# Depthwise-convolution bands read out of on-chip strips in long pieces, and x turned with 128 rows

## The chip, the cores and the metric

One Trainium2 chip with 8 cores. The same program runs on all eight; the metric is the device time, in microseconds, of the slowest core. Five cores hold three images each; the sixteenth image is worked on by the other three cores, whose output is the same.

## The reference

The input x is 16 images of 192 channels and 32x32 pixels, float32. Cut to what matters:

```
w_sym = (w + rot90(w) + rot180(w) + rot270(w)) / 4          # 7x7 per channel
x  = x + depthwise_conv7x7(layernorm_over_channels(x), w_sym)
t  = tokens of x                                            # (pixel, channel)
h  = quantize_groupwise(layernorm(t) @ sign(W1 - mean)^T + b1)   # 192 -> 768
h  = gelu(h)
t  = t + quantize_groupwise(h @ sign(W2 - mean)^T + b2)          # 768 -> 192
out = t turned back to images
```

The quantization takes the largest absolute value over a group of three images, which is why a core holds one group: both quantizations are a barrier in the core.

## The kernel before, in words

A core's three images are stacked as 105 rows (three times 32 image rows and 3 rows of zeros), called R. The work is written out by hand for every engine; the order is that of the program text, and semaphores join the engines.

**Turning x (lines 884 to 907).** x lands as `NATL` (128 channels as partitions) and `NATU` (the other 64). For each of 16 steps j TensorE turns two image columns: two transposes from NATL (`turn_first`, line 886) and two from NATU (`turn_last`, line 890), with 105 columns of x as the stationary operand. ScalarE copies each step from PSUM to `X` (`bring`, line 392), VectorE takes the sums for the normalization (line 585). Steps 0 to 7 use the eight PSUM banks; steps 8 to 15 each wait for a bank, with three filler matmuls ahead.

**The kernel's strips.** VectorE adds the four rotations of the 7x7 weights (lines 567 to 577; line 571 is the scaling) and writes a high and a low float16 part into `KQ`, 96 partitions with two channels each, in which every tap row is padded with zeros to KTAP = 70 numbers. ScalarE's queue stores KQ to device memory as `kz_d` (line 387), one strip of 560 numbers per channel.

**The bands.** The convolution is done by TensorE as a product with banded matrices. The 192 channels are 12 units (k = 0 to 11) of 16 channels. The band of a unit is a tile of 128 partitions: four blocks of 32 partitions, one block per channel of a group of four; partition l of a block holds the channel's strip read with a start that is 2 numbers later for each l. Line 269 loads one block with one DMA of SyncE's queue: 32 partitions, 8 pieces of RUN = 484 numbers (968 bytes) each, out of `kz_d`. So there are 4 DMAs to a unit and 48 in all. Half of a block's places (the other c of two) stays zero. There are four slots for bands: three in the tile `area`, the fourth in `late`. They are zeroed once (lines 298, 306 by GpSimd, 552 and 578 by VectorE, semaphores `blank`). From unit 4 on, SyncE waits at line 265 until the convolution of the unit four before has ended. After unit 1's bands the same queue issues the four loads of the second part's weights (lines 273 and 275).

**The convolution (lines 958 to 980).** For unit k TensorE waits for the unit's four DMAs, then does 56 matmuls (line 932), in between the transposes of unit k + 2 (line 919). ScalarE (line 423) and VectorE (line 640) bring the turned columns to `XT` as high and low parts. VectorE adds the result to X (lines 651, 654).

**After it.** Statistics, transposes to tokens, first product (line 1030), quantization barrier, GELU, second product (lines 1070, 1074), second barrier, final sum and the stores: `out<-XT` reads 128 partitions of SBUF (line 279), `out<-xn_words` reads 64 partitions (line 282).

Of the kernel before, what the change touches and what calls it, by code (L numbers as in the profile page):

```python
# [77 lines left out]
def build(nc, x, cw, w1, b1, w2, b2, gain, out):  # L78
    ctx = ExitStack()
    with ctx:  # L80
        def sb(name, shape, dt=F32):
            return ctx.enter_context(nc.sbuf_tensor(name, shape, dt))

        def sem(name):
            return ctx.enter_context(nc.semaphore(name))

        kz_d = nc.dram_tensor("kz_d", (C, STRIP), F16).ap()

# [5 lines left out]
        OUTU = xn_words[0:C1, 0:B * PIX].rearrange("p (b h w) -> p b h w", b=B, h=H)  # L94


        BW = UG * CG * RUN // 2
        AREA = (SLOTS - 1) * BW + 2 * R * W + GROUPS * (3 * C + HID)
        area = sb("area", [P, AREA])
        TTW, HIW = 4 * 3 * NT // 2, HIR * MT * NT // 2  # L100
        late = sb("late", [P, TTW + HIW])
        BANDF = [area[:, i * BW:(i + 1) * BW] for i in range(SLOTS - 1)] + [late[:, 0:BW]]
        BAND = [f.bitcast(F16).rearrange("p (q c n) -> p q c n", q=2 * UG, c=PC) for f in BANDF]
        at = (SLOTS - 1) * BW
        NATL = area[:, at:at + R * W].rearrange("p (n w) -> p n w", w=W)
        NATU = area[0:C1, at + R * W:at + 2 * R * W].rearrange("p (n w) -> p n w", w=W)
        between = area[:, at:at + 2 * R * W].rearrange("p (b n) -> p b n", b=2 * B)[:, :, H * W:]
        fold1 = area[:, at:at + GROUPS * 3 * C // 2].rearrange("p (g n) -> p g n", g=GROUPS)
        fold2 = area[:, at + GROUPS * 3 * C // 2:at + GROUPS * (3 * C + HID) // 2].rearrange("p (g n) -> p g n", g=GROUPS)
        at += 2 * R * W  # L110
        w1w = area[:, at:at + GROUPS * 3 * C].rearrange("p (g n) -> p g n", g=GROUPS)
        at += GROUPS * 3 * C
        w2w = area[:, at:at + GROUPS * HID].rearrange("p (g n) -> p g n", g=GROUPS)
# [6 lines left out]
        at = NCH * MT * NT  # L120
# [6 lines left out]
        XT = sb("XT", [P, NU * UG, 2, XROW], F16)  # L127
# [13 lines left out]
        identf = sb("identf", [P, P])  # L141
# [4 lines left out]
        KQ = sb("KQ", [C // 2, 2, KS + 1, HP, 2], F16)  # L146
        b1s = sb("b1s", [P, MT])
        b2s = sb("b2s", [P, 2])
        gains = sb("gains", [P, 1])
        eps = sb("eps", [P, 2])  # L150
        ST = sb("ST", [R, W, 6])
        SB = sb("SB", [R, W, 6])
        DF = sb("DF", [R, W])
# [11 lines left out]
        bank = [psum[:, i * 512:(i + 1) * 512] for i in range(8)]  # L165
# [13 lines left out]
        top = [gs[:, k:k + 1] for k in range(2)]  # L179

        consts = sem("consts"); rims = sem("rims"); pads = sem("pads"); blank = [sem(f"blank{i}") for i in range(SLOTS)]; ld_k = sem("ld_k"); ker_step = sem("ker_step")
        kq_zero = sem("kq_zero"); st_ker = sem("st_ker"); ld_x = [sem(f"ld_x{i}") for i in range(2)]; ld_b = sem("ld_b"); ld_w = sem("ld_w")
        tr1 = sem("tr1"); ev_x = sem("ev_x"); bn = sem("bn"); mom = sem("mom"); vsum = sem("vsum"); var = sem("var")
        sd = sem("sd"); rs = sem("rs"); nm = sem("nm"); xnA = sem("xnA"); xnP = sem("xnP"); xnV = sem("xnV")
        ld_band = [sem(f"ld_band{i}") for i in range(SLOTS)]
# [16 lines left out]

        def band_source(k, c):

            return bass.AP(tensor=kz_d.tensor, offset=(k * UC + c) * STRIP,
                           ap=[[2, W], [PC * STRIP, 2 * UG], [1, RUN]])

        def piece(q):

# [41 lines left out]
        @block.sync  # L251
        def _(sp):
            for b in range(B):
                sp.dma_start(NATL[:, b * HP:b * HP + H, :], x[b, 0:P].rearrange("c (h w) -> c h w", h=H)).then_inc(ld_x[0], 16)
            for b in range(B):
                sp.dma_start(NATU[:, b * HP:b * HP + H, :], x[b, P:C].rearrange("c (h w) -> c h w", h=H)).then_inc(ld_x[1], 16)

            f1 = w1[0:GROUPS * 3 * RP1, :].rearrange("(g p r) c -> p g (r c)", g=GROUPS, r=3)
            f2 = w2[0:GROUPS * RP2, :].rearrange("(g p) f -> p g f", g=GROUPS)
            sp.wait_ge(st_ker, 16)  # L260
            for k in range(NU):
                if k < SLOTS:
                    sp.wait_ge(blank[k], 1)
                else:
                    sp.wait_ge(conv, 2 * (k - SLOTS + 1))
                for i in range(CG):
                    c = i % PC
                    dst = BANDF[k % SLOTS][i * W:(i + 1) * W].bitcast(F16).rearrange("p (q c n) -> p q c n", q=2 * UG, c=PC)
                    sp.dma_start(dst[:, :, c, :], band_source(k, c)).then_inc(ld_band[k % SLOTS], 16)  # L269
                if k == 1:  # L270
                    sp.wait_ge(ld_x[1], 16 * B)
                    for rp in (slice(0, RP1 // 16 * 16), slice(RP1 // 16 * 16, RP1)):
                        sp.dma_start(w1w[rp], f1[rp]).then_inc(ld_w, 16)
                    for rp in (slice(0, RP2 // 16 * 16), slice(RP2 // 16 * 16, RP2)):
                        sp.dma_start(w2w[rp], f2[rp]).then_inc(ld_w, 16)
            for b in range(B):
                for i, (a, z) in enumerate(FINAL[b]):
                    sp.wait_ge(finL, sum(len(f) for f in FINAL[:b]) + i + 1)
                    sp.dma_start(out[b, 0:P, a * W:z * W], OUTL[:, b, a:z].rearrange("p h w -> p (h w)")).then_inc(st_out, 16)
                sp.wait_ge(finV, b + 1)  # L280
                sp.wait_ge(finP, b + 1)
                sp.dma_start(out[b, P:C], OUTU[:, b].rearrange("p h w -> p (h w)")).then_inc(st_out, 16)
            sp.wait_ge(st_out, 16 * (B + sum(len(f) for f in FINAL)))

        @block.gpsimd
        def _(pool):
# [6 lines left out]
            pool.wait_ge(consts, 1)  # L293
            diagonal(identf[:, :])
            pool.memset(eps[:, 0:1], 1e-6 / (XSC * XSC)).then_inc(consts, 1)
            pool.memset(eps[:, 1:2], 1e-5 / (XSC * XSC)).then_inc(consts, 1)
            pool.memset(between, 0.0).then_inc(rims, 1)
            pool.memset(BANDF[0], 0.0).then_inc(blank[0], 1)  # L298
            pool.memset(ident[:, :], 0.0).then_inc(consts, 1)
            pool.wait_ge(consts, 5)  # L300
            diagonal(ident[:, :])
            pool.memset(ones[:, :], 1.0).then_inc(consts, 1)  # L302
            whole = XT[:, :, :, :].rearrange("p g l n -> p (g l) n")
            pool.memset(whole[:, :, 0:R].rearrange("p g (b h) -> p g b h", b=B)[:, :, :, 0:PAD], 0.0).then_inc(pads, 1)
            pool.memset(whole[:, :, R:], 0.0).then_inc(pads, 1)
# [3 lines left out]
            t, df, sm, vr = piece(0)  # L309
# [24 lines left out]
            n = 0  # L334
# [40 lines left out]
        def _(act):  # L375
# [7 lines left out]
            for e in range(2):  # L383
                act.dma_start(b2s[e * C1:(e + 1) * C1, 1:2], b2[P:C].rearrange("(p o) -> p o", o=1)).then_inc(ld_b, 16)
            act.dma_start(gains[:, :], gain).then_inc(ld_b, 16)
            act.wait_ge(ker_step, 9)
            act.dma_start(kz_d.rearrange("(p s) n -> p (s n)", s=2), KQ[:, :, :, :, :].rearrange("p s a t l -> p (s a t l)")) \
                .then_inc(st_ker, 16)

            def bring(j):  # L390
                act.wait_ge(tr1, j + 1)
# [36 lines left out]
            n = GROUPS * 3 * RP1  # L428
# [18 lines left out]
            for k in range(NU):  # L447
# [7 lines left out]
                for i in range(*SIGNS.get(k, (0, 0))):  # L455
# [3 lines left out]
                    else:  # L459
                        q = i - GROUPS  # L460
# [88 lines left out]
        def _(dve):  # L549
            v = nc.vector  # L550
# [13 lines left out]
            n = 0  # L564
# [10 lines left out]
            v.tensor_copy(taps[0], kacc[:, :, :, :]).then_inc(ker_step, 1)  # L575
            dve.wait_ge(ker_step, 8)
            v.tensor_tensor(out=taps[1], in0=kacc[:, :, :, :], in1=taps[0], op=ALU.subtract).then_inc(ker_step, 1)
            v.memset(BANDF[2], 0.0).then_inc(blank[2], 1)
            v.memset(wsum[:, :], 0.0).then_inc(bias_step, 1)


# [293 lines left out]
        def _(pe):  # L875
# [7 lines left out]

            def turn_first(j):
                for i in range(2):
                    t.transpose(bank[j % 8][0:R, i * C:i * C + P], NATL[:, :, 2 * j + i], identf[:, :])  # L886

            def turn_last(j):
                for i in range(2):
                    last = t.transpose(bank[j % 8][0:R, i * C + P:(i + 1) * C], NATU[:, :, 2 * j + i], identf[0:C1, 0:C1])  # L890
                last.then_inc(tr1, 1)

            pe.wait_ge(consts, 6)
            keep_busy(7, ident, P, BUSY_START, 2 * C)
            pe.wait_ge(rims, 1)
            pe.wait_ge(ld_x[0], 16 * B)
            for j in range(8):
                turn_first(j)
# [24 lines left out]
            def convolve(k, g):  # L923


                for pair in range(2):
                    if g == 0:
                        pe.wait_ge(xlo, 2 * k + pair + 1)
                    q = 2 * g + pair
                    o = sums[k % 2][:, q * P:(q + 1) * P].rearrange("p (c n) -> p c n", c=PC)  # L930
                    for a in range(KS):
                        last = t.matmul(o, XT[:, k * UG + g, pair, a:a + R], BAND[k % SLOTS][:, q, :, a * KTAP:a * KTAP + 2 * W],  # L932
                                        start=(a == 0), stop=(a == KS - 1))
                return last

# [189 lines left out]
```

## Time and profile before

| | |
|---|---|
| median of 3 runs | 194.03 us (193.76 to 194.37) |
| the profiled execution's own time | 194.06 us |
| its span, slowest core (core 6) | 192.2 us; the cores lie between 189.0 and 192.2 |
| granted TensorE clock, mean | 0.904 to 0.927 of full |
| TensorE matmuls busy | 153.6 us, 80% |
| VectorE busy | 145.2 us, 76% |
| ScalarE busy | 109.1 us, 57% |
| GpSimd busy | 59.2 us, 31% |
| moved by DMA | 18.29 MB |

The span is the time from a core's first to its last instruction; the execution's own time is 1.9 us longer. Busy shares are means over stages with different limits: the stage of the convolution is about the time from 38 to 93 us, the two products come after it, the stores last. In the groups of instructions the idle time stands behind the bar, with what ended it. The chain of waits goes back from the last instruction to what released each step.

### The profile page before, as it was taken

Reading aid. Unit: us, or ns where it says so; the run is one execution under the profiler, and the core shown is the slowest. Engines: PE = TensorE matmul, PEld = TensorE weight load, DVE = VectorE, ACT = ScalarE, POOL = GpSimd, SP = SyncE. Lnnn points to the kernel's source line nnn. Section 1 sums busy time; section 2 is a strip of 40 time slices with the busy share of each in tenths; the row PEclk is TensorE's granted clock in tenths of the full one; section 3 lists DMA queues with packets and bytes.
Section 4 is the critical chain, followed back from the end, with each engine's and each line's share of the span. In section 5 each row is a group of like instructions: output and inputs, shape, how many; then the busy total and the mean of one; then the engine's idle time right before and its main releaser. Section 6 shows DMA issues by size and latency. Waiting matters only on the chain.

```text
span 192.2 us, 3930 instructions; the slowest of 8 cores (189.0 to 192.2 us)
## 1 busy us (share of the span) xinstructions
PE 153.6 (80%) x1588; PEld 120.9 (63%) x1588; DVE 145.2 (76%) x314; ACT 109.1 (57%) x179; POOL 59.2 (31%) x84
## 2 busy tenths in 40 slices
PE   0599995889997677888989999997999999992000
PEld 0599773889997677888946766753846666561000
DVE  6589762747756555789869989899599999716993
ACT  3004436952221165789685998888999988323100
POOL 8950245799910000000308693000000000000940
PEclk9999555799999999999999999999999999998555
DMA  5883999996899999991000000000000000000446
GB/s 127 238 158 102 205 202 137 176 204 137 135 213 206 206 207 205 210 205 21 5 0 0 3 0 0 0 3 0 0 0 3 2 0 3 2 0 0 136 160 194
DMA packets 16504, 18.29 MB, mean 95 GB/s; under 512 B 2377, under 2 KB 14793, under 8 KB 16486
## 3 DMA queue, kind: packets, MB, share of 16 engines
q1 hardware_dynamic: 15030, 17.79, 46.6%
q10 hardware_dynamic: 1456, 0.26, 1.0%
q8 instruction: 12, 0.20, 0.5%
q14 instruction: 6, 0.05, 0.1%
HBM read 15.47 MB, written 2.57 MB: 94 GB/s over the span
## 4 chain that ended last, share of the span: by engine, by line
PE 55%; DVE 14%; DMA 12%; ACT 7%; SPq 4%; POOL 3%; DVEq 2%; issue 1%; POOLq 0%
DMA late<-kz_d 12%; PE psum L1030 11%; PE psum L1070 11%; PE psum L932 10%; PE psum L1074 6%; PE psum L882 5%; PE psum L890 4%; SPq L269 4%; PE psum L886 4%; DVE xn_words L871 3%; ACT XT L495 3%; DVE XT L868 2%; ACT xn_words L409 2%; DVE am L761 2%; POOL area L298 2%; DVEq L80 2%
## 5 line engine op out<-in xcount | busy, mean ns | idle before, releaser
L932 PE MATMUL psum<-area,XT 128*105 128x128 f16 x504 | 31.3, 218 | 6.1 <-DMA area<-kz_d 5.2
L932 PEld LDWEIGHTS psum<-area,XT 128*105 128x105 f16 x504 | 29.7, 126 | 7.1 <-DMA area<-kz_d 5.8
L423 ACT ACTIVATE XT<-psum 64x384 f16<-64x384 f32 x24 | 11.8, 493 | 26.9 <-PE psum L919 26.6
L640 DVE TENSOR_TENSOR XT<-psum,XT 64x384 f16<-64x384 f32 x24 | 13.4, 560 | 16.6 <-ACT XT L423 16.2
L371 POOL TENSOR_TENSOR xn_words<-area,XT 64x512 f32<-64x512 f32 x3 | 7.4, 2490 | 60.3 <-ACT area L546 60.3
L485 ACT ACTIVATE area<-psum,b1s 128x768 f32<-128x768 f32 x24 | 21.6, 902 | 5.0 <-PE psum L1030 4.1
L882 PE MATMUL psum<-ident 128*128 128x128 f16 x148 | 15.2, 277 | 9.3 <-POOL ones L302 7.0
L761 DVE TENSOR_REDUCE am<-area 128x1 f32<-128x1536 f32 (+2 forms) x14 | 20.9, 1513 | 1.0 <-ACT area L485 0.9
L523 ACT ACTIVATE area<-area,gm 128x768 f32<-128x768 f32 x24 | 20.6, 930 | 0.4 <-DVE gm L808 0.4
L392 ACT ACTIVATE X<-psum 105x384 f32<-105x384 f32 x16 | 7.1, 501 | 21.5 <-PE psum L890 21.5
L882 PEld LDWEIGHTS psum<-ident 128*128 128x128 f16 x148 | 12.7, 126 | 10.3 <-POOL ident L288 7.0
L363 POOL TENSOR_SCALAR xn_words<-X,VR,SM 105x192 f32<-105x192 f32 x24 | 14.1, 692 | 9.9 <-DVE xn_words L744 8.1
L822 DVE TENSOR_TENSOR area<-area,late 128x768 f16<-128x768 f32 x16 | 16.0, 1055 | 0.1
L1030 PE MATMUL psum<-late,W1A 128*128 128x384 f16 x48 | 15.7, 327 | 0.3 <-DVE late L753 0.2
L1030 PE MATMUL psum<-late,W1Q 128*128 128x384 f16 x48 | 15.6, 326 | 0.0
L1030 PE MATMUL psum<-late,W1M 128*128 128x384 f16 x48 | 15.6, 326 | 0.0
L341 POOL TENSOR_TENSOR area<-area 51x1440 f32<-51x1440 f32 (+7 forms) x8 | 14.8, 1851 | 1.7 <-DVE xn_words L615 1.2
L1070 PE MATMUL psum<-area,W2F 128*128 128x384 f32 x32 | 12.4, 509 | 0.0
L348 POOL TENSOR_TENSOR ST<-ST 105x32 f32<-105x32 f32 x1 | 0.3, 292 | 37.8 <-DVE ST L676 37.8
L932 PE MATMUL psum<-late,XT 128*105 128x128 f16 x168 | 10.3, 218 | 1.7 <-DMA late<-kz_d 1.7
L932 PEld LDWEIGHTS psum<-late,XT 128*105 128x105 f16 x168 | 9.8, 126 | 1.9 <-DMA late<-kz_d 1.9
L817 DVE CAST late<-area 128x768 f16<-128x768 f32 x16 | 8.4, 561 | 2.6 <-ACT area L523 2.5
(153 smaller groups left out, 330.9 us busy)
## 6 DMA issues: line engine op xcount, KB each, us to landing
area<-kz_d SPq DMA_DIRECT2D x36, 242.0 KB, 10.1
late<-kz_d SPq DMA_DIRECT2D x12, 242.0 KB, 10.9
area<-x SPq DMA_DIRECT2D x3, 512.0 KB, 7.7
out<-XT SPq DMA_DIRECT2D x2, 512.0 KB, 2.8
area<-x SPq DMA_DIRECT2D x3, 256.0 KB, 10.3
out<-xn_words SPq DMA_DIRECT2D x3, 256.0 KB, 2.9
area<-w SPq DMA_DIRECT2D x1, 540.0 KB
area<-w SPq DMA_DIRECT2D x1, 480.0 KB
```

The source lines that it names most:

```text
L341: pool.tensor_tensor(out=f[0:rp, :, 0:width], in0=src[0:rp, :, 0:width], in1=src[0:rp, :, width:2 * width], op=ALU.add).then_inc(fold, 1)
L363: last = pool.tensor_scalar(XN[:, w, :], X[:, w, :], VR[:, w:w + 1], SM[:, w:w + 1], ALU.mult, ALU.add)
L423: act.activation(halves(k, pair, 0), turned4(k, pair), ACT.Copy).then_inc(xhi, 1)
L485: act.activation(Y2[s][:, m], m1p[c % 2], ACT.Identity, bias=b1s[:, m:m + 1], scale=1.0).then_inc(ev1, 1)
L523: act.activation(y, y, ACT.Gelu, scale=gm[:, 5:6]).then_inc(gelu, 1)
L640: v.tensor_tensor(out=halves(k, pair, 1), in0=turned4(k, pair), in1=halves(k, pair, 0), op=ALU.subtract) \
L761: v.tensor_reduce(am[:, i:i + 1], Y2[s][:, m0:m1], AX.XYZ, ALU.max, apply_absolute_value=True).then_inc(amx, 1)
L822: v.tensor_tensor(out=YL[u][:, m, :], in0=Y[u][:, m, :], in1=HI[:, u % HIR, m, :], op=ALU.subtract) \
L882: t.matmul(bank[on][:, at:at + n], m[:, 0:P], m[:, 0:n], start=True, stop=True)
L932: last = t.matmul(o, XT[:, k * UG + g, pair, a:a + R], BAND[k % SLOTS][:, q, :, a * KTAP:a * KTAP + 2 * W], start=(a == 0), stop=(a == KS ...
L1030: last = t.matmul(m1p[c % 2][:, h], wt[:, m * P:(m + 1) * P], TT[:, (2 * s + h) % 4, n, :], start=(n == 0), stop=(n == 2))
L1070: return t.matmul(m2a[u % 2], w[:, 0:P], src, start=first, stop=last)
```

## The change

The strips are laid out in device memory anew: `kz_d` has two rows, one for each c; in a row the strips of 96 channels follow each other, KCH = 490 numbers each. Two DMAs store them (the second writes the last 70 zeros of each row). SyncE then loads them into a new tile `SK` of SBUF: 24 partitions, of which partition c * 12 + k holds the 8 strips that the four-channel groups of unit k take for c. A band DMA now reads out of one partition of SK, 32 overlapping windows of RUN = 3914 numbers (7828 bytes) that begin 2 numbers apart, and writes one piece into each of 32 partitions. A unit's four DMAs read partition k, 12 + k, k, 12 + k of SK. The matmuls' band operand has another address order and the same values.

With it go other edits: the transposes of x take 128 columns of x and write 128 rows of PSUM, of which 105 are used, with NATU and NATL laid so that the reading goes on into defined data; GpSimd waits for the finished KQ before it zeroes the margins of XT and the fourth slot; the third slot is zeroed by ScalarE (a copy of a zero over 7840 numbers) and no longer by VectorE.

```diff
-STRIP = (KS + 1) * KTAP
-RUN = (KS - 1) * KTAP + 2 * W
+KCH = KS * KTAP
+KALL = C // 2 * KCH + KTAP
+RUN = 2 * UG * KCH - KTAP + 2 * W
+SKW = (2 * UG * KCH + KTAP) // 2
...
-        kz_d = nc.dram_tensor("kz_d", (C, STRIP), F16).ap()
+        kz_d = nc.dram_tensor("kz_d", (PC, KALL), F16).ap()
...
-        BW = UG * CG * RUN // 2
+        BW = UG * CG * KCH // 2
...
+        late = sb("late", [P, BW + SKW])
+        SK = late[0:2 * NU, BW:BW + SKW].bitcast(F16)
...
         def band_source(k, c):
-            return bass.AP(tensor=kz_d.tensor, offset=(k * UC + c) * STRIP,
-                           ap=[[2, W], [PC * STRIP, 2 * UG], [1, RUN]])
+            return bass.AP(tensor=SK.tensor, offset=SK.offset + (c * NU + k) * 2 * (BW + SKW), ap=[[2 * (BW + SKW), 1], [2, W], [1, RUN]])
...
-            sp.wait_ge(st_ker, 16)
+            sp.wait_ge(st_ker, 32)
+            for c in range(PC):
+                sp.dma_start(SK[c * NU:(c + 1) * NU], bass.AP(tensor=kz_d.tensor, offset=c * KALL, ap=[[2 * UG * KCH, NU], [1, 2 * SKW]])) \
+                    .then_inc(ld_sk, 16)
+            sp.wait_ge(ld_sk, 16 * PC)
...
-                    dst = BANDF[k % SLOTS][i * W:(i + 1) * W].bitcast(F16).rearrange("p (q c n) -> p q c n", q=2 * UG, c=PC)
-                    sp.dma_start(dst[:, :, c, :], band_source(k, c)).then_inc(ld_band[k % SLOTS], 16)
+                    sp.dma_start(BAND[k % SLOTS][i * W:(i + 1) * W, c, 0:RUN], band_source(k, c)).then_inc(ld_band[k % SLOTS], 16)
...
+            pool.memset(eps[:, 2:3], 0.0).then_inc(kq_zero, 1)
...
+            pool.wait_ge(ker_step, 9)
             whole = XT[:, :, :, :].rearrange("p g l n -> p (g l) n")
...
+            act.wait_ge(kq_zero, 2)
+            act.dma_start(kz_d[:, 0:KALL - KTAP].rearrange("s (p n) -> p s n", n=KCH),
+                          KQ[:, :, 0:KS, :, :].rearrange("p s a t l -> p s (a t l)")).then_inc(st_ker, 16)
+            act.dma_start(kz_d[:, KALL - KTAP:].rearrange("(o s) n -> o s n", o=1),
+                          KQ[0:1, :, KS, :, :].rearrange("p s t l -> p s (t l)")).then_inc(st_ker, 16)
+            act.activation(BAND[2][:, :, :].rearrange("p c n -> p (c n)"), eps[:, 2:3].broadcast_to([P, 2 * BW]), ACT.Copy) \
+                .then_inc(blank[2], 1)
...
-            v.memset(BANDF[2], 0.0).then_inc(blank[2], 1)
...
-                    t.transpose(bank[j % 8][0:R, i * C:i * C + P], NATL[:, :, 2 * j + i], identf[:, :])
+                    t.transpose(bank[j % 8][:, i * C:i * C + P], NATL[:, :, 2 * j + i], identf[:, :])
...
-                        last = t.matmul(o, XT[:, k * UG + g, pair, a:a + R], BAND[k % SLOTS][:, q, :, a * KTAP:a * KTAP + 2 * W],
+                        last = t.matmul(o, XT[:, k * UG + g, pair, a:a + R], BAND[k % SLOTS][:, :, q * KCH + a * KTAP:q * KCH + a * KTAP + 2 * W],
```

## Rows read from the trace of the kernel before

**Rows 1.** The page: the span in 40 slices of 4.8 us.

```profile
PEclk9999555799999999999999999999999999998555
DMA  5883999996899999991000000000000000000446
GB/s 127 238 158 102 205 202 137 176 204 137 135 213 206 206 207 205 210 205 21 5 0 0 3 0 0 0 3 0 0 0 3 2 0 3 2 0 0 136 160 194
```

**Rows 2.** The chain that ended last, in time: start, us, what.

```profile
40.36 1.89 PE psum L932 x28
...
58.30 12.15 DMA late<-kz_d
...
78.14 11.04 DMA late<-kz_d
89.18 0.04 issue
89.22 3.35 PE psum L932 x56
92.57 0.49 PE psum L946 x15
```

**Rows 3.** Groups of instructions: the convolution's matmuls.

```profile
L932 PE MATMUL psum<-area,XT 128*105 128x128 f16 x504 | 31.3, 218 | 6.1 <-DMA area<-kz_d 5.2
L932 PE MATMUL psum<-late,XT 128*105 128x128 f16 x168 | 10.3, 218 | 1.7 <-DMA late<-kz_d 1.7
```

**Rows 4.** Windows: length, five engines' busy us, clock, DMA share, GB/s.

```profile
60.00:85.00 25.00, 19.89 (x335) 19.15 (x336) 14.99 (x38) 12.81 (x20) 0.00 (x0) 1.00 1.12 207
```

**Rows 5.** DMA issues: KB of each, us from issue to landing.

```profile
area<-kz_d SPq DMA_DIRECT2D x36, 242.0 KB, 10.1
area<-w SPq DMA_DIRECT2D x1, 540.0 KB
area<-w SPq DMA_DIRECT2D x1, 480.0 KB
kz_d<-KQ ACTq DMA_DIRECT2D x1, 210.0 KB, 2.8
area<-w SPq DMA_DIRECT2D x1, 90.0 KB
area<-w SPq DMA_DIRECT2D x1, 33.8 KB
```

**Rows 6.** Timeline of the last stores: when SyncE's queue issued them.

```profile
180.86 0.52 SPq L282 DMA_DIRECT2D out<-xn_words  x1
183.78 0.33 SPq L279 DMA_DIRECT2D out<-XT  x1
187.88 0.33 SPq L279 DMA_DIRECT2D out<-XT  x1
```

**Rows 7.** Windows of 0.3 us in these stores, columns as in rows 4.

```profile
182.20:182.50 0.30, 0.00 (x0) 0.00 (x0) 0.30 (x1) 0.00 (x0) 0.30 (x1) 0.50 1.02 218
185.00:185.30 0.30, 0.00 (x0) 0.00 (x0) 0.30 (x1) 0.00 (x0) 0.00 (x0) 0.50 1.06 437
189.00:189.30 0.30, 0.00 (x0) 0.00 (x0) 0.00 (x0) 0.00 (x0) 0.00 (x0) 0.50 1.03 423
```

**Rows 8.** Timeline of the start: the strips' path.

```profile
8.19 4.21 DVE L571 TENSOR_SCALAR kacc<-kacc 96x98 f32<-96x98 f32 x1
9.01 3.32 POOL L306 MEMSET late<- 128x3872 f32 x1
13.06 0.34 ACTq L387 DMA_DIRECT2D kz_d<-KQ  x1
15.84 4.34 SPq L269 DMA_DIRECT2D area<-kz_d  x8
```

**Rows 9.** Groups, shapes apart: weight loads of the turns (105 columns; 128 columns).

```profile
L886 PEld LDWEIGHTS psum<-identf,area 128*105 128x105 f32 x32 | 6.8, 283 | 0.2 <-issue 0.2
L989 PEld LDWEIGHTS psum<-identf,X 105*128 105x128 f32 x32 | 3.0, 140 | 1.6 <-ACT area L485 1.4 <-ACT W2F L442 0.2
```

**Rows 10.** Timeline: the first eight steps' turns, and ScalarE's first copies.

```profile
11.78 3.04 PEld L886 LDWEIGHTS psum<-identf,area 128*105 128x105 f32 x16 [0.17 <-issue]
16.89 3.16 ACT L392 ACTIVATE X<-psum 105x384 f32<-105x384 f32 x8 [14.13 <-PE psum L890]
```

**Rows 11.** Groups: three ScalarE shapes.

```profile
L485 ACT ACTIVATE area<-psum,b1s 128x768 f32<-128x768 f32 x24 | 21.6, 902 | 5.0 <-PE psum L1030 4.1
L480 ACT ACTIVATE late<-psum 128x384 f16<-128x384 f32 x8 | 3.9, 490 | 0.0
L435 ACT ACTIVATE W1A<-psum 128x765 f16<-128x765 f16 x1 | 1.5, 1480 | 0.0
```

**Rows 12.** Windows around the end of TensorE's work, columns as in rows 4.

```profile
176.00:177.00 1.00, 0.00 (x0) 0.00 (x0) 0.90 (x5) 0.38 (x1) 0.00 (x0) 0.72 0.00 0
177.00:178.00 1.00, 0.00 (x0) 0.00 (x0) 1.00 (x2) 1.00 (x3) 0.51 (x1) 0.50 0.00 0
```

More of the change, by code:

```diff
@@ L94, in build @@
         OUTU = xn_words[0:C1, 0:B * PIX].rearrange("p (b h w) -> p b h w", b=B, h=H)
-        BW = UG * CG * RUN // 2
-        AREA = (SLOTS - 1) * BW + 2 * R * W + GROUPS * (3 * C + HID)
+        BW = UG * CG * KCH // 2
+        AREA = (SLOTS - 1) * BW + (R + P) * W + GROUPS * (3 * C + HID)
         area = sb("area", [P, AREA])
         TTW, HIW = 4 * 3 * NT // 2, HIR * MT * NT // 2
-        late = sb("late", [P, TTW + HIW])
+        late = sb("late", [P, BW + SKW])
+        SK = late[0:2 * NU, BW:BW + SKW].bitcast(F16)
         BANDF = [area[:, i * BW:(i + 1) * BW] for i in range(SLOTS - 1)] + [late[:, 0:BW]]
-        BAND = [f.bitcast(F16).rearrange("p (q c n) -> p q c n", q=2 * UG, c=PC) for f in BANDF]
+        BAND = [f.bitcast(F16).rearrange("p (c n) -> p c n", c=PC) for f in BANDF]
         at = (SLOTS - 1) * BW
-        NATL = area[:, at:at + R * W].rearrange("p (n w) -> p n w", w=W)
-        NATU = area[0:C1, at + R * W:at + 2 * R * W].rearrange("p (n w) -> p n w", w=W)
-        between = area[:, at:at + 2 * R * W].rearrange("p (b n) -> p b n", b=2 * B)[:, :, H * W:]
+        NATU = area[0:C1, at:at + P * W].rearrange("p (n w) -> p n w", w=W)
+        NATL = area[:, at + R * W:at + (R + P) * W].rearrange("p (n w) -> p n w", w=W)
+        between = [area[:, at:at + 2 * R * W].rearrange("p (b n) -> p b n", b=2 * B)[:, :, H * W:],
+                   area[:, at + 2 * R * W:at + (R + P) * W]]
         fold1 = area[:, at:at + GROUPS * 3 * C // 2].rearrange("p (g n) -> p g n", g=GROUPS)
         fold2 = area[:, at + GROUPS * 3 * C // 2:at + GROUPS * (3 * C + HID) // 2].rearrange("p (g n) -> p g n", g=GROUPS)
-        at += 2 * R * W
+        at += (R + P) * W
         w1w = area[:, at:at + GROUPS * 3 * C].rearrange("p (g n) -> p g n", g=GROUPS)
@@ L149, in build @@
         gains = sb("gains", [P, 1])
-        eps = sb("eps", [P, 2])
+        eps = sb("eps", [P, 3])
         ST = sb("ST", [R, W, 6])
@@ L181, in build @@
         consts = sem("consts"); rims = sem("rims"); pads = sem("pads"); blank = [sem(f"blank{i}") for i in range(SLOTS)]; ld_k = sem("ld_k"); ker_step = sem("ker_step")
-        kq_zero = sem("kq_zero"); st_ker = sem("st_ker"); ld_x = [sem(f"ld_x{i}") for i in range(2)]; ld_b = sem("ld_b"); ld_w = sem("ld_w")
+        kq_zero = sem("kq_zero"); st_ker = sem("st_ker"); ld_x = [sem(f"ld_x{i}") for i in range(2)]; ld_b = sem("ld_b"); ld_sk = sem("ld_sk"); ld_w = sem("ld_w")
         tr1 = sem("tr1"); ev_x = sem("ev_x"); bn = sem("bn"); mom = sem("mom"); vsum = sem("vsum"); var = sem("var")
@@ L295, in _ @@
             pool.memset(eps[:, 0:1], 1e-6 / (XSC * XSC)).then_inc(consts, 1)
+            pool.memset(eps[:, 2:3], 0.0).then_inc(kq_zero, 1)
             pool.memset(eps[:, 1:2], 1e-5 / (XSC * XSC)).then_inc(consts, 1)
-            pool.memset(between, 0.0).then_inc(rims, 1)
+            for rim in between:
+                pool.memset(rim, 0.0).then_inc(rims, 1)
             pool.memset(BANDF[0], 0.0).then_inc(blank[0], 1)
@@ L386, in _ @@
             act.wait_ge(ker_step, 9)
-            act.dma_start(kz_d.rearrange("(p s) n -> p (s n)", s=2), KQ[:, :, :, :, :].rearrange("p s a t l -> p (s a t l)")) \
-                .then_inc(st_ker, 16)
+            act.wait_ge(kq_zero, 2)
[5 more added lines that the diff above has]
+                .then_inc(blank[2], 1)
             def bring(j):
@@ L885, in turn_first @@
                 for i in range(2):
-                    t.transpose(bank[j % 8][0:R, i * C:i * C + P], NATL[:, :, 2 * j + i], identf[:, :])
+                    t.transpose(bank[j % 8][:, i * C:i * C + P], NATL[:, :, 2 * j + i], identf[:, :])
             def turn_last(j):
                 for i in range(2):
-                    last = t.transpose(bank[j % 8][0:R, i * C + P:(i + 1) * C], NATU[:, :, 2 * j + i], identf[0:C1, 0:C1])
+                    last = t.transpose(bank[j % 8][:, i * C + P:(i + 1) * C], NATU[:, :, 2 * j + i], identf[0:C1, 0:C1])
                 last.then_inc(tr1, 1)
@@ L894, in _ @@
             keep_busy(7, ident, P, BUSY_START, 2 * C)
-            pe.wait_ge(rims, 1)
+            pe.wait_ge(rims, 2)
             pe.wait_ge(ld_x[0], 16 * B)
```

## The prediction

> **What bounds the kernel now.** I read the slices first: the DMA engines are busy from the start to about 88 us and nearly idle from there until the stores [rows 1]. So whatever the change does to the bands acts before 88 us; the products and barriers behind are untouched. The chain of waits comes next: in the convolution it runs through band loads twice, 12.15 us and 11.04 us from issue to landing, and the last unit's 56 matmuls begin at 89.22 us, 0.04 us after such a landing [rows 2]. The groups say how much TensorE pays for it: idle before the convolution's matmuls is 6.1 + 1.7 = 7.8 us, of which 5.2 + 1.7 = 6.9 us is ended by a band's DMA [rows 3]. That is all that faster bands could give. From 60 to 85 us the DMAs run level at 207 GB/s [rows 4]: a stage bound by its transfers, if only just (TensorE is busy for 19.89 of the 25 us).
>
> **The bands' rate, the term that decides.** Today 48 DMAs of 242 KB (247,808 bytes) pass [rows 5]; afterwards 48 of 32 x 7828 = 250,496 bytes, 12.02 MB. The destination stays as it is: 32 partitions to a DMA. Eight times fewer and longer pieces can help little: 207 GB/s now against the 218 GB/s of the nearest plateau [rows 4, 7]. What is new is the source: each DMA, with all its engines, reads one partition of SBUF.
>
> No row shows a read of one partition, but the stores show what a read loses with fewer partitions. The store issued at 180.86 us reads 64 partitions and runs at 218 GB/s; those issued at 183.78 and 187.88 us read 128 partitions and run at 437 and 423 GB/s, with the DMA engines fully busy in both cases (share 1.02, 1.06, 1.03) [rows 6, 7]. Half the partitions, half the rate, to the digit: so SBUF is read through ways that belong to partitions, and the engines queue at them. If there are as many ways as DMA engines (16), one carries 437 / 16 = 27 GB/s. One partition then gives 27 GB/s at most, and the two partitions of a unit together 54.6 if they lie on different ways and both are always in use.
>
> Bounds from the rows alone: the lowest is a strict share per partition, 437 / 128 = 3.4 GB/s, or 6.8 for two, which would make 12.02 MB / 6.8 = 1770 us; the highest is no limit at the source, where the writes' 207 to 218 GB/s stay the bound. Their geometric middle is sqrt(3.4 x 207) = 26.5 GB/s for a partition, beside the 27 of one way. I take 27.
>
> The Trainium skill (SBUF — State Buffer, section on the DMA port swizzle) goes further down than these rows: eight partitions share one port, 4 partitions were measured at 27.6 GB/s, and bits 4 to 2 of the partition's number choose the port. The 218 and 437 GB/s agree. By its map partition k and partition 12 + k always lie on different ports; its figure alone would make the bands 12.02 MB / 55.2 = 218 us with both ports in use, 436 us with one at a time. It speaks against this change.
>
> Do both ways work at the same time? A ring takes its DMAs in order, c = 0, 1, 0, 1. All engines begin at the first way together. But an engine that finishes its two pieces a little early has the second way to itself, gets through many times faster, and comes back ahead of the rest: a small lead grows, and the engines should spread over both. I take 50 GB/s: 54.6 x 207 / 218 (what the bands reach of a plateau) is 51.8, less a little for moments in which one way is empty. The bands take 12.02 MB / 50 = 240 us, 20 us to a unit, against 12 x 4.8 = 57 us at today's rate.
>
> **When they start.** The scaling at line 571 lasts 4.21 us and ends as GpSimd's memset of the fourth slot ends (9.01 + 3.32 = 12.33) [rows 8]; I read it as held up by GpSimd. GpSimd now waits for KQ, so the store leaves about 3.8 us earlier, at 9.3 instead of 13.06. It takes 2.8 us [rows 5]; then two loads of SK at about the same, behind what is left of the loads of x on the same rings. 9.3 + 2.8 + 2.8 and half a microsecond of issue is 15.4; with x in the way I take 16.5 (bounds 15 and 20), against 15.84 now [rows 8].
>
> **Behind the first two units** stand the weight loads, 540 + 480 + 90 + 33.8 KB = 1.17 MB, 5.7 us at 207 GB/s [rows 4, 5]. They need none of the two ways, so part of them runs beside bands of engines that are ahead: 3 us (0 to 5.7).
>
> **The sum.** 16.5 + 240 + 3, and 1 us until the last is seen: the last unit's matmuls begin at 260.5. From there the work is the old one: 192.2 - 89.22 = 103.0 us to the end of the span [rows 2]. TensorE comes cold: it now stands for over 15 us before each unit. After its work at 175 us the granted clock went from 0.72 to 0.50 within two microseconds (the lower level, 1.2 GHz) [rows 12], while the convolution now has 1.00 [rows 4]. The last unit's 3.35 us of matmuls [rows 2] at half the clock cost up to 3.35 more; with the small turns behind it I add 3 (0 to 7). Span 366.5; with the 1.9 us that this execution has around its 192.2 (own time 194.06, against the median's 194.03) 368.4. Forecast 368 us.
>
> **Edits that this covers.**
> - x with 128 rows: 64 transposes. A weight load of 105 columns took 283 ns on average over both clock levels and 3.04 / 16 = 190 ns at the full clock, one of 128 columns 140 ns [rows 9, 10]. At best 64 x 50 ns = 3.2 us less; if the load goes with its columns, 64 x 283 x 23 / 105 = 4.0 us more. I take 2 less, by the nearer row. The first unit's bands land at about 37 us, the second's at 57, and the convolution started at 40.36 [rows 2]: from unit 1 on it waits for bands either way, so nothing of this is seen. The Trainium skill (TensorE: Matmul & The Clock Gate, section on the weight-path perf modes) grants the fast load for 128 weights unless they are float32; these are float32, so by it the 4.0 us would come, and rival 2 below would end at 198 instead of 192. The trace disagrees with it, 140 against 190 ns.
> - ScalarE's zeroing, 7840 numbers: (902 - 490) / 384 = 1.07 ns a number makes 8.4 us, by the slowest shape 1480 / 765 = 1.93 ns makes 15 us [rows 11]. It starts at about 10.3 and ends at 18.7 (to 25.5), and the copies queue behind it; the first began at 16.89 [rows 10]. So 1.8 us (to 8.6) late for the turns, and SyncE's unit 2 waits for it; both lie under unit 0's and 1's bands, 16.5 to 57.
> - GpSimd's later zeroing of XT and of slot 3 ends at about 15, before either is wanted. VectorE loses a memset of 3.3 us in a stretch in which it waited.
>
> Uncovered, these come to about -2 + 1.8 = 0 (from -3 to +9).
>
> **Rivals.**
> 1. One way at a time. The rings stay in step, or one of the two is stuck behind the other's reads: 27.3 x 0.95 = 26 GB/s in all, 12.02 / 26 = 462 us. Sum 16.5 + 462 + 5.7 + 1 + 103.0 + 3 + 1.9 = 593 us. For it: in-order rings and an equal start. Against it: nothing holds a leader back, since a landing of 10.1 us at an issue every 1.2 us (242 KB at 207 GB/s) [rows 4, 5] shows eight DMAs in flight. The same time would come if such a DMA were dealt to one engine.
> 2. No limit at the source, the other side. Reads of one partition pass at the writes' rate, as the overlapping windows in device memory do now (207 GB/s). Then units 4 to 11, whose slots come free one by one, take 8 x 1.002 MB / 207 to 218 GB/s = 38.7 to 36.8 us against 38.3 now, the turns and zeroing give about 0: 194.1 - 1 - 1 (a start of the turns that GpSimd no longer delays) = 192 us. It decides from a rate of about 200 GB/s upwards: below that a unit's 1.002 MB takes over 5 us, and eight units cost more than the 38.3 us of now. Against it stand 218 and 437 GB/s in the stores: two partitions would have to give nearly all of what 64 gave.
> 3. Narrower than a way: a partition gives half of 27 or less, down to 3.4 GB/s. Above 593 us; 1.9 + 103 + 3 + 20 + 12.02 MB / 13.6 GB/s = 1010 us at a quarter of the forecast's rate.
>
> **How the numbers follow.** Forecast with its own range of 340 (16 + 220 at the full 54.6 GB/s, 103, 1.9) to 430: 0.60. Rival 1, with mixtures between it and the forecast (430 to 600): 0.22. Rival 2: 0.12. Rival 3: 0.06. The range of 340 to 600 leaves 0.18 out. Faster by over 0.3% (what a measurement of this kernel can tell from no change) comes from rival 2 alone, 0.09 of its 0.12; 0.02 of it within 0.3%, 0.01 slower; with the rest slower 0.89.
>
> **What would show it.** In the slices GB/s near 50 for 240 us with the DMA engines shown busy throughout; landings of tens of microseconds; idle time before line 932 of about 200 us, ended by bands; the clock at 0.50 in most of the convolution; line 571 under 1 us; weight loads of line 886 at 140 to 200 ns. Rival 1 shows 26 GB/s, rival 2 over 200. I am wrong in the main step if two partitions give above 60 GB/s, and in its size if below 45.

## The result, and the profile after

The kernel after takes 364.5 us (median of 4 runs, 362.37 to 367.86), the kernel before beside it 194.2 us: 1.8735 times as long, interval 1.8653 to 1.8817. The forecast was 368 us, and its own range 340 to 430. The profiled execution is the longest of the four, 367.86 us, with core 0 at 366.0 us and the other cores between 357.8 and 361.0; where a size matters the text reads core 5 (357.9 us).

The page after, to be laid beside [rows 1]; a slice is now 9.15 us:

```profile
PEclk9998576755658585655658565857599999999975
DMA  7697988998888998998889999999100000000025
GB/s 186 120 27 51 54 52 66 134 62 50 55 53 52 56 57 36 41 54 55 56 54 56 56 53 56 55 56 51 9 1 2 0 2 0 2 1 3 0 84 174
```

The DMA engines are as busy as before, at a quarter of the rate, and for 28 of these slices (256 us) in place of 18 of 4.8 us (86 us). Only the slice with the weight loads (134) stands out, since those come from device memory. The groups and the waits, against [rows 3]:

```profile
L945 PE MATMUL psum<-area,XT 128*105 128x128 f16 x504 | 46.9, 274 | 127.0 <-DMA area<-late 127.0
L945 PE MATMUL psum<-late,XT 128*105 128x128 f16 x168 | 16.1, 281 | 36.4 <-DMA late<-late 36.4
```

TensorE stands for 163.4 us before the same 672 matmuls, where it stood 7.8 us, and all of it is ended by a band's DMA. A matmul also takes 274 instead of 218 ns. The chain in time, against [rows 2]:

```profile
240.50 4.82 SPq L275
245.37 15.17 DMA late<-late
260.58 5.94 PE psum L945 x56
```

The last unit's matmuls begin at 260.58 us on core 0 and take 5.94 us at a mostly lower clock, 3.35 before. On core 5, windows of the stage (length, five engines' busy us, clock, DMA share, GB/s), against [rows 4]:

```profile
50.00:60.00 10.00, 0.75 (x14) 0.60 (x11) 1.65 (x3) 0.00 (x0) 0.00 (x0) 0.66 0.86 64
60.00:70.00 10.00, 5.86 (x60) 5.71 (x60) 2.50 (x4) 0.98 (x2) 0.00 (x0) 0.66 1.04 127
70.00:100.00 30.00, 6.49 (x60) 6.35 (x60) 2.50 (x4) 0.99 (x2) 14.63 (x8) 0.56 0.90 55
100.00:130.00 30.00, 12.01 (x120) 11.72 (x120) 3.69 (x7) 1.98 (x4) 0.00 (x0) 0.59 0.93 55
160.00:200.00 40.00, 14.53 (x149) 14.25 (x150) 5.00 (x8) 5.53 (x9) 0.00 (x0) 0.63 0.95 55
```

From 70 us on 55 GB/s, level: two times 27.5. The first two windows hold the weight loads. The start, core 0, against [rows 8]:

```profile
7.91 0.21 DVE L585 TENSOR_SCALAR kacc<-kacc 96x98 f32<-96x98 f32 x1
9.17 1.14 ACTq L399 DMA_DIRECT2D kz_d<-KQ  x1
16.01 0.74 SPq L265 DMA_DIRECT2D late<-kz_d  x2
33.07 0.74 PEld L932 LDWEIGHTS psum<-identf,xn_words 105*128 105x128 f32 x8 [1.28 <-issue]
```

The scaling of the 7x7 weights takes 0.21 us instead of 4.21, so the strips leave 4 us earlier; but SyncE can load SK only at 16.0, 6.8 us after the second store's issue. I read that as the stores sharing the engines with the loads of x. TensorE's first transpose of the convolution is at 33.1 us on core 0, 4.8 us earlier than on the same core before (37.93), and nothing comes of it, since the bands are later still.

### The profile page after: what moved, and what is told of

Its sections match the earlier page's. It is cut to its first block, busy times and chain, and to the rows that moved or that the text cites. A ratio compares the mean times of both kernels' runs of the same rounds, so it can differ in the third digit from the quotient of the medians.

```text
span 366.0 us, 3936 instructions; the slowest of 8 cores (357.8 to 366.0 us)
## 1 busy us (share of the span) xinstructions
PE 170.7 (47%) x1588; PEld 139.3 (38%) x1588; DVE 138.6 (38%) x313; ACT 115.5 (32%) x180; POOL 59.2 (16%) x86
## 4 chain that ended last, share of the span: by engine, by line
SPq 61%; PE 18%; DMA 9%; DVE 7%; ACT 2%; issue 1%; DVEq 1%; ACTq 0%
SPq L275 59%; PE psum L1043 6%; PE psum L1083 6%; DMA late<-late 4%; PE psum L1087 3%; DMA kz_d<-KQ 2%; PE psum L945 2%; SPq L279 2%; DMA kraw<-cw 2%; DVE xn_words L884 1%; ACT XT L509 1%; DVE XT L881 1%; DVE am L774 1%; DMA late<-kz_d 1%; SPq L281 1%
## 5 line engine op out<-in xcount | busy, mean ns | idle before, releaser
L945 PE MATMUL psum<-area,XT 128*105 128x128 f16 x504 | 46.9, 274 | 127.0 <-DMA area<-late 127.0
L945 PEld LDWEIGHTS psum<-area,XT 128*105 128x105 f16 x504 | 45.2, 177 | 128.2 <-DMA area<-late 128.2
L945 PE MATMUL psum<-late,XT 128*105 128x128 f16 x168 | 16.1, 281 | 36.4 <-DMA late<-late 36.4
L945 PEld LDWEIGHTS psum<-late,XT 128*105 128x105 f16 x168 | 15.6, 184 | 36.8 <-DMA late<-late 36.8
L664 DVE SCALAR_TENSOR_TENSOR X<-psum,X 105x512 f32<-105x512 f32 (+1 forms) x13 | 8.5, 651 | 29.3 <-PE psum L945 29.1
L895 PE MATMUL psum<-ident 128*128 128x128 f16 x148 | 13.8, 263 | 10.2 <-POOL ones L310 7.7
L372 POOL TENSOR_SCALAR xn_words<-X,VR,SM 105x192 f32<-105x192 f32 x24 | 13.9, 681 | 24.7 <-DVE xn_words L757 23.0
L895 PEld LDWEIGHTS psum<-ident 128*128 128x128 f16 x148 | 11.9, 121 | 10.8 <-POOL ident L294 7.7
L598 DVE BATCH_NORM_STATS2 ST<-X 105x6 f32<-105x192 f32 x32 | 8.7, 343 | 8.7 <-ACT X L406 8.7
## 6 DMA issues: line engine op xcount, KB each, us to landing
area<-late SPq DMA_DIRECT2D x36, 244.6 KB, 15.4
```

Of the source, the lines that this page charges most:

```text
L895: t.matmul(bank[on][:, at:at + n], m[:, 0:P], m[:, 0:n], start=True, stop=True)
```

## The experiments

**1. The source or the pieces?** The kernel after, the bands read from device memory in the same long pieces:

```diff
-            return bass.AP(tensor=SK.tensor, offset=SK.offset + (c * NU + k) * 2 * (BW + SKW), ap=[[2 * (BW + SKW), 1], [2, W], [1, RUN]])
+            return bass.AP(tensor=kz_d.tensor, offset=c * KALL + k * 2 * UG * KCH, ap=[[2, W], [1, RUN]])
```

> The kernel after, only that a band DMA reads its 7828-byte pieces from kz_d in device memory again (strips laid end to end as after); the load of SK is still made and waited for, nobody reads it. Source theory (one partition of SBUF is read through one way of 27 GB/s, two ways to a unit): the limit goes, the bands run at 207 to 218 GB/s. They start at 19.7 us as after; units 0 to 3 and the weights end at about 45, eight more units at 4.8 us end at about 83.5, against 89.2 before, so about 189 us (186 to 192). Rival, piece length (few long pieces, 2 to an engine, hold the engines up): about 55 GB/s stays, 360 us.

Measured: 193.22 us (190.85 to 201.29, 10 runs), 0.9898 of before (0.9846 to 0.995). The page, slices of 4.8 us:

```profile
GB/s 110 244 149 41 40 215 209 154 169 207 217 228 226 220 230 227 222 215 33 5 0 0 3 0 0 0 3 0 0 0 3 2 0 3 2 0 0 137 161 193
```

The limit is gone with the source alone; pieces of 7828 bytes even pass faster (220 to 230 in these slices) than those of 968 (205 to 210, [rows 1]). It gains 1% and not the expected 2.5%. This kernel still makes the detour through SK, and the two slices of 41 and 40 GB/s are that wait. The expectation had the start of the bands at 19.7 us; in the profiled execution seven cores begin at 17.5 to 19.6 us and end at 187.7 to 188.8, and the slowest core begins at 23.45 and ends at 192.3.

**2. A way that partitions share?** SK's two rows of a unit in partitions k and 32 + k; beside it a kernel in which all DMAs of a unit read partition k (it leaves out the strips of c = 1). This kernel and the others up to the end of experiment 4 ran once each.

```diff
-        SK = late[0:2 * NU, BW:BW + SKW].bitcast(F16)
+        SK = late[0:32 + NU, BW:BW + SKW].bitcast(F16)
...
-            return bass.AP(tensor=SK.tensor, offset=SK.offset + (c * NU + k) * 2 * (BW + SKW), ap=[[2 * (BW + SKW), 1], [2, W], [1, RUN]])
+            return bass.AP(tensor=SK.tensor, offset=SK.offset + (c * 32 + k) * 2 * (BW + SKW), ap=[[2 * (BW + SKW), 1], [2, W], [1, RUN]])
...
-                sp.dma_start(SK[c * NU:(c + 1) * NU], bass.AP(tensor=kz_d.tensor, offset=c * KALL, ap=[[2 * UG * KCH, NU], [1, 2 * SKW]])) \
+                sp.dma_start(SK[c * 32:c * 32 + NU], bass.AP(tensor=kz_d.tensor, offset=c * KALL, ap=[[2 * UG * KCH, NU], [1, 2 * SKW]])) \
```

> The kernel after, only that SK's two rows of a unit lie in partitions k and 32 + k instead of k and 12 + k. If the limit belongs to a way that partitions 32 apart share (the Trainium skill, SBUF - State Buffer, section on the DMA port swizzle, says that they do): 27.5 GB/s in all, bands 12.02 MB / 27.5 = 437 us instead of 219, about 580 us. If the limit belongs to a single partition, or to the engines: no change, 362 us.

> The kernel after, only that all four DMAs of a unit read partition k (the strips of c = 1 are left out, c = 0's are taken for them). Way theory: 27.5 GB/s, about 580 us, the same as with partitions k and 32 + k. Narrower-partition theory (a partition gives less than its way): slower than that kernel. Engine theory (55 GB/s is what 16 engines do with such pieces from any SBUF source): 362 us.

Measured: 568.05 and 564.89 us. A window of each, first of k and 32 + k, then of one partition:

```profile
150.00:400.00 250.00, 43.56 (x452) 42.53 (x452) 19.26 (x43) 14.41 (x24) 0.00 (x0) 0.55 0.97 28
```

```profile
150.00:400.00 250.00, 41.59 (x452) 40.56 (x452) 22.09 (x53) 17.31 (x27) 0.00 (x0) 0.57 0.97 28
```

28 GB/s in both. So the limit is not the partition's own but that of something which k and 32 + k share and k and 12 + k do not: the way of the forecast. A limit that 16 engines have with such pieces is excluded too, since it would have left 55 GB/s and 362 us.

**3. Two ways at once, and how far engines spread.** Four ways, with SK held twice (partitions k, 12 + k, 24 + k, 36 + k, one for each DMA of a unit):

```diff
-            return bass.AP(tensor=SK.tensor, offset=SK.offset + (c * NU + k) * 2 * (BW + SKW), ap=[[2 * (BW + SKW), 1], [2, W], [1, RUN]])
+            return bass.AP(tensor=SK.tensor, offset=SK.offset + (i * NU + k) * 2 * (BW + SKW), ap=[[2 * (BW + SKW), 1], [2, W], [1, RUN]])
...
-            for c in range(PC):
-                sp.dma_start(SK[c * NU:(c + 1) * NU], bass.AP(tensor=kz_d.tensor, offset=c * KALL, ap=[[2 * UG * KCH, NU], [1, 2 * SKW]])) \
+            for i in range(CG):
+                sp.dma_start(SK[i * NU:(i + 1) * NU], bass.AP(tensor=kz_d.tensor, offset=i % PC * KALL, ap=[[2 * UG * KCH, NU], [1, 2 * SKW]])) \
...
-                    sp.dma_start(BAND[k % SLOTS][i * W:(i + 1) * W, c, 0:RUN], band_source(k, c)).then_inc(ld_band[k % SLOTS], 16)
+                    sp.dma_start(BAND[k % SLOTS][i * W:(i + 1) * W, c, 0:RUN], band_source(k, i)).then_inc(ld_band[k % SLOTS], 16)
```

> The kernel after, only that SK is held twice: 48 partitions, and the four DMAs of a unit read partitions k, 12 + k, 24 + k, 36 + k. Way theory: four ways, 110 GB/s, bands 12.02 / 110 = 109 us; with start at 20.5, weights 5.7, the last landing, and the 103 us behind: 242 us (235 to 265, as engines must spread over four). If engines spread over two ways only by luck, less: up to 300. Engine theory: no change, 362 us.

Measured: 366.3 us, the same as after; my expectation of 242 us was wrong. If the four partitions lie on four ways, more ways in the queue are not more ways in use. No run shows by itself that k, 12 + k, 24 + k and 36 + k are four: were they only two ways, 366 us would follow as well. The new theory, that engines are spread over two neighbouring DMAs and no further, was put to the order of the DMAs:

```diff
-                for i in range(CG):
+                for i in (0, 2, 1, 3):
                     c = i % PC
```

> The kernel after, only the order of a unit's four DMAs changed: partitions k, k, 12 + k, 12 + k instead of k, 12 + k, k, 12 + k. Doubling the ways to four gained nothing, so the new theory is that the engines are spread over two neighbouring DMAs of the queue and no further. Then two neighbours share a way half of the time: between 27.5 and 55 GB/s, about 37 GB/s, bands 325 us, about 470 us in all (420 to 540). Rival (engines spread over three or more DMAs, and 55 GB/s is a bound of another kind): 362 us as after.

Measured: 452.72 us. The window from 100 to 300 us:

```profile
100.00:300.00 200.00, 47.00 (x487) 46.00 (x488) 20.52 (x43) 14.12 (x25) 7.28 (x4) 0.59 0.91 40
```

40 GB/s, where an order k, 12 + k, k, 12 + k has 55: with the same partitions, the same bytes and the same number of DMAs, the neighbours in the queue decide. This run does not depend on how many ways there are beyond two. With one DMA in flight at a time:

```diff
                     sp.dma_start(BAND[k % SLOTS][i * W:(i + 1) * W, c, 0:RUN], band_source(k, c)).then_inc(ld_band[k % SLOTS], 16)
+                    sp.wait_ge(ld_band[k % SLOTS], 16 * (CG * (k // SLOTS) + i + 1))
```

> The kernel after, but SyncE waits after each band DMA until it has landed, so that one is in flight. Way theory: a DMA alone takes 250,496 bytes / 28 GB/s = 9.0 us, and issue and landing add 1.5 to 2.5 us: 48 x 11 = 528 us, with 20 + 6 + 105 about 660 us. Rival (one DMA alone could have 55 GB/s): 48 x 6.5 = 312 us, 440 us.

Measured: 644.31 us; the DMA issues say of each band:

```profile
area<-late SPq DMA_DIRECT2D x36, 244.6 KB, 10.7
```

10.7 us for 250,496 bytes. At 28 GB/s the bytes alone take 8.9 us, which leaves 1.8 us for issue and landing; at 55 GB/s the rival of the expectation had 6.5 us. So a DMA alone gets one way's rate. Over all bands, the time that each piece of 7828 bytes took in the trace (all cores, ns) is:

```
                        least    5%   25%  median   75%   95%
k and 32 + k              296  2910  4461    4466  4472  4612
k, 12 + k (after)         294   296  1307    2214  2953  4325
four ways                 294   296  1096    2037  3035  4465
k, k, 12 + k, 12 + k      294   296  1232    3774  4467  4489
device memory, long       294   496   542     571   595   631
```

On one way the engines share evenly: half of the pieces take 4461 to 4472 ns, and 16 x 7828 bytes in 4466 ns are 28 GB/s. The shortest piece takes 294 ns; I read it as that of an engine that has a way to itself. With two ways in turn the times lie all over between the two, as they should if some engines run ahead. The trace does not say which engine moved a piece, so the leader himself is not seen.

What keeps it at two neighbours is not settled. Three rows speak of it, SyncE's issues (ns least, median, most) in the kernel after, core 5:

```profile
L275 SPq DMA_DIRECT2D area<-late x36: 507/4539/7914, 17.4 to 218.5; - x36
```

and with the source in device memory, core 5:

```profile
L275 SPq DMA_DIRECT2D area<-kz_d x36: 302/419/668, 18.4 to 68.1; - x36
```

and with the source in SBUF but one DMA in flight (the last run above):

```profile
L275 SPq DMA_DIRECT2D area<-late x36: 502/502/765, 20.9 to 483.8; - x36
```

In the kernel after the issue is held up, 4.54 us against 0.42, although the descriptors are as many. The source does not make it so, as the run with one DMA in flight has 0.50. The issue has the pace of the queue: a band at 55 GB/s takes 4.55 us, and on one way, at 8.9 us to a band, core 5's issues take 9.4 us in the median. So few DMAs are in flight (a landing of 15.4 us at an issue every 4.6 us is three), and the engines can't be spread over more than these. The kernel of experiment 1 had about nine (10.4 us at one every 1.1 us) without its queue being held up. Why SyncE is held after three DMAs in one kernel and not after nine in the other is open.

**4. Many ways within one DMA.** Each of the 32 destination partitions has a source partition of its own. The kernel leaves out the strips of units 2 to 11; the bytes moved stay.

```diff
-            return bass.AP(tensor=SK.tensor, offset=SK.offset + (c * NU + k) * 2 * (BW + SKW), ap=[[2 * (BW + SKW), 1], [2, W], [1, RUN]])
+            return SK[(k % 2 * PC + c) * W:(k % 2 * PC + c + 1) * W, 0:RUN]
...
-            for c in range(PC):
-                sp.dma_start(SK[c * NU:(c + 1) * NU], bass.AP(tensor=kz_d.tensor, offset=c * KALL, ap=[[2 * UG * KCH, NU], [1, 2 * SKW]])) \
+            for n in range(2 * PC):
+                sp.dma_start(SK[n * W:(n + 1) * W, 0:RUN], bass.AP(tensor=kz_d.tensor, offset=n % PC * KALL + n // PC * 2 * UG * KCH, ap=[[2, W], [1, RUN]])) \
```

> The kernel after, but a band DMA reads 32 partitions of SBUF, each with its own copy of the strips, shifted by 2 numbers; the bytes, the pieces, the destination and the count of DMAs stay. Only units 0 and 1's strips are held (32 partitions times 4), and all other units take theirs: the strips of units 2 to 11 are left out. Way theory: 32 partitions give eight ways, as the stores' 64 did with 218 GB/s, so the bands run at 200 GB/s and more, and the kernel takes about 191 us (187 to 197; its copies cost 1 MB more of loads at the start). Rival (any SBUF source is slow with pieces of this kind, or for the bands' number of DMAs in flight): 300 us and more.

Measured: 197.47 us (before beside it 192.85), half a microsecond above my span; its bands begin only at 21.1 to 26.4 us, behind the loads of the copies. Two windows:

```profile
65.00:75.00 10.00, 9.55 (x158) 9.35 (x156) 6.84 (x16) 3.30 (x7) 0.18 (x1) 1.00 1.00 230
75.00:85.00 10.00, 8.69 (x149) 8.22 (x148) 6.42 (x15) 6.98 (x12) 0.00 (x0) 1.00 1.00 228
```

SBUF as a source gives 228 to 230 GB/s when the source lies in 32 partitions. The rival that any SBUF source is slow is out. The number of partitions is not the measure, though: 64 of them gave the stores 218 GB/s [rows 7], no more than 32 give here.

**5. The covered edits by themselves,** in the kernel before, and then the version without SK. The turns of x:

```diff
-                    t.transpose(bank[j % 8][0:R, i * C:i * C + P], NATL[:, :, 2 * j + i], identf[:, :])
+                    t.transpose(bank[j % 8][:, i * C:i * C + P], NATL[:, :, 2 * j + i], identf[:, :])
```

> The kernel before, with one edit of the change: the transposes of x take 128 columns and write 128 rows. In the kernel after, the first turn to columns began at 33.1 instead of 38.5 us. If that is worth something by itself: the convolution starts 5 us earlier, slots come free earlier, the idle of the DMAs at 45 to 50 us goes, and the last band lands at about 83 instead of 89: 189 us (187.5 to 192). If the bands' transfers alone set the end, the start of TensorE changes nothing: 194 us.

Measured: 192.82 us (6 runs), 0.9848 of before (0.9792 to 0.9903), which is a gain, but less than expected (189 us, 187.5 to 192). The early strips alone:

```diff
+            pool.wait_ge(ker_step, 9)
             whole = XT[:, :, :, :].rearrange("p g l n -> p (g l) n")
...
+            act.activation(BANDF[2].bitcast(F16), eps[:, 2:3].broadcast_to([P, 2 * BW]), ACT.Copy).then_inc(blank[2], 1)
...
-            v.memset(BANDF[2], 0.0).then_inc(blank[2], 1)
```

> The kernel before, with only the early strips: GpSimd waits for KQ before it zeroes XT's margins and slot 3, ScalarE zeroes slot 2. Line 571 falls from 4.2 us to 0.2; the first bands come up to 4 us earlier, but slots 0 to 3 then wait for the convolution, which starts no earlier: 193.5 us (192.5 to 195). If the stream's start sets the end: 190 us.

Measured: 194.72 us (12 runs), 0.9974 (0.9937 to 1.0012): nothing that can be told. Both:

> The kernel before, with both edits together. The band stream then starts earlier and has no idle: 187 us (185 to 190).

Measured: 192.98 us (6 runs), 0.9869 (0.9818 to 0.9921): the turns' gain and no more, 6 us above the 187 us expected. In the profiled execution the bands begin at 18.93 and 18.08 us on the two slowest cores, where the others have 13.9 to 16.9. I read it so that the early strips are lost where they would count; no run separates it. Last the kernel after without SK, with the band source of experiment 1, bands in long pieces straight from device memory:

```diff
-            for c in range(PC):
-                sp.dma_start(SK[c * NU:(c + 1) * NU], bass.AP(tensor=kz_d.tensor, offset=c * KALL, ap=[[2 * UG * KCH, NU], [1, 2 * SKW]])) \
-                    .then_inc(ld_sk, 16)
-            sp.wait_ge(ld_sk, 16 * PC)
```

> The kernel after without SK: strips laid end to end in device memory, bands in pieces of 7828 bytes read from there, and no load of SK before them. To both edits of the run beside it this adds the long pieces: 224 instead of 207 GB/s in the stream, 4.45 instead of 4.8 us to a unit, for eight units 3 us: 184.5 us (182 to 188).

Measured: 190.73 us (189.83 to 193.62, 6 runs), 0.9774 of before (0.9719 to 0.9828). It is better than both kernels by its interval and has the lowest median of all, though its interval overlaps that of the turns alone (0.9792 to 0.9903). It is 6 us short of what I expected. Its stream runs as thought:

```profile
50.00:60.00 10.00, 8.38 (x142) 8.15 (x140) 6.29 (x12) 2.69 (x6) 3.20 (x3) 1.00 1.02 227
```

Its cores end between 181.6 and 188.8 us, and the slowest sets the time; the fast ones (181.6 to 181.9) are about where I had expected all of them. Before the convolution's matmuls core 3 (188.8) stands for 7.8 us and core 0 (181.6) for 1.7; of core 3's idle time bands end only 1.4 us, and for 5.8 us the profile shows no cause. The cores with bands from 14.5 to 15.0 us on end at 181.6 to 185.1, those with bands from 16.2 to 18.2 on at 186.1 to 188.8. Whether the one makes the other is open.

## Why the prediction was right, and what it had wrong, point by point

- The bound before: right. The stage was bound by its transfers, and the rest of the kernel was untouched: from the last unit's start to the end core 5 takes 357.9 - 252.2 = 105.7 us, forecast 103 + 3.
- The rate, the deciding term: a way of 28 GB/s that some partitions share is shown. That the stores' 218 and 437 GB/s [rows 7] meant ways that belong to partitions is borne out by experiments 2 and 4, but not that half the partitions are always half the rate: 32 gave 228. One partition gives 28 GB/s (27 taken), and by the rule of the Trainium skill (SBUF — State Buffer, section on the DMA port swizzle) on which partitions share a port, k and 32 + k had to share and k and 12 + k had not: the trace agrees, 28 against 55 GB/s.
- That both ways work at once: right. The reason given holds in part. Pieces between 294 and 4466 ns fit engines that run ahead, but "nothing holds a leader back" was wrong: I counted eight DMAs in flight from the kernel before, the kernel after has three, and the order of the DMAs decides (experiment 3). That two ways sufficed for this kernel, whose neighbours always lie on different ways, was luck in the argument. The rate was mis-sized: 50 GB/s taken, 55 measured, so 12.02 MB cost 219 us and not 240. I had taken off the share by which the bands stayed under the plateau before (207 of 218); with long pieces there is no such loss (28 GB/s to a way, 224 GB/s and more without the limit).
- Against that stood a slow start, which I had left out: from 20 to 30 us the DMAs run at 25 to 42 GB/s over the cores (38 on core 5), as they would if all engines began on the same way. The weights cost more than the 3 us taken (bound 5.7): from 50 to 70 us core 5 moves 0.64 + 1.27 = 1.91 MB, of which 1.17 are weights; the remaining 0.74 MB of bands are 0.36 less than 55 GB/s would give, 6.5 us. The last unit's start, forecast 260.5 us, was 252.2 on core 5. From the first band to there it is 235 us, forecast 244. So the total came within 1% partly because the misses cancel.
- The start was missed by 1 to 5 us: forecast 16.5 (bounds 15 and 20), measured 17.3 to 21.3 over the cores. The store of the strips, which I took at its old 2.8 us, took 5.3 to 8.6 us until SyncE went on; I read it as held up by the loads of x.
- The clock: right in kind, not in degree. I wrote 0.50 for most of the stage; the windows from 70 us on show 0.56 to 0.63. On core 5 a unit's matmuls begin at 0.50 (124 to 128 us); the upper level comes near their end and is still granted at 130 to 134 us, when TensorE stands idle. The last unit took 4.7 to 6.1 us over the cores, within its bound of 6.7.
- The turns with 128 rows, covered here: I took 2 us less and 1.8 more for the zeroing, and the convolution's preparation came 4.8 us earlier on core 0, 2.8 on core 5 and 3.9 on core 6. The weight loads of line 886 went from 280 to 196 ns in the median. I had counted only the weight loads' difference; the matmuls of the same transposes fell as well. Two of them at each clock level, first before (core 0, 1.00 and 0.50), then after (core 5, 1.00 and 0.50):

```profile
20.62 0.57 PE L886 MATMUL psum<-identf,area 128*105 128x128 f32 x2
29.16 0.70 PE L886 MATMUL psum<-identf,area 128*105 128x128 f32 x2
```

```profile
18.62 0.43 PE L899 MATMUL psum<-identf,area 128*128 128x128 f32 x2
20.97 0.64 PE L899 MATMUL psum<-identf,area 128*128 128x128 f32 x2
```

  A whole turn step goes from 1.18 to 0.91 us at the upper level and from 1.47 to 1.27 at the lower, so 16 steps give 3.2 to 4.3 us by themselves. The rest on core 0 is the clock: before, it fell to 0.50 at 22 us, in the middle of the turns; after, core 0 keeps 1.00 to the end of them at about 25 us, while core 5 falls at 19. ScalarE's zeroing took 6.74 us, under my 8.4, and ended at 17.1. So this term was mis-sized by 3 to 5 us, and it is seen only where the limit is gone: the turns alone give the kernel before 1.5%. Rival 2's sum of 192 us lies between the two kernels without the limit all the same, 193.2 us with the detour through SK and 190.7 without it.
- Idle before the convolution's matmuls: 163 us, forecast about 200. That is the 55 against 50 GB/s (21 us), and matmuls that take 63 us in place of 42, which I had not subtracted from the idle. Landings of 15.4 us, forecast "tens": three DMAs in flight, not eight.
- Rival 1 (one way at a time, 593 us) exists, but needs both rows on one way: 568 us.

## What to carry to other kernels

Ask of a DMA not only how many partitions it writes but how many it reads: a source in one partition of SBUF passed 28 GB/s here, an eighth of what device memory gave with the same pieces and destination (224 GB/s and more). Strips that many partitions read were better left in device memory. Copying them to as many partitions as they go to lifts the limit as well, but gained nothing over the kernel before (197.47 against 192.85 us). And look at the stores at the end of a trace: their rates with 64 and 128 partitions told what no band DMA showed.

## What the runs showed of the hardware that I had not expected

- Sources on different ways add up only between DMAs close to each other in a queue: pairing the DMAs of one way gave 40 GB/s (452.7 us) in place of 55, and four source partitions in turn gave no more than two (366.3 us).
- SyncE's issue of a band takes 4.54 us in the median when about three slow DMAs are in flight, 0.50 us when no other is, and 0.42 us for the same pieces from device memory with about nine in flight.
- Pieces of 7828 bytes to 32 partitions pass at 224 to 248 GB/s (55 to 75 us, all cores of the two kernels that read them from device memory), where those of 968 bytes had 203 to 214 in the kernel before.
- A transpose of float32 with 128 columns of x instead of 105 is faster, although more columns are computed: two matmuls take 0.43 in place of 0.57 us at the upper clock level, and 0.64 in place of 0.70 at the lower.
